# First weights on two queues, an earlier table load, more zero products, later waits for low halves, and new orders

### Which function is being tuned?

```python
x = x + _L0_attn_ref(_layernorm(x), wq, wk, wv, wo, w1, w2, w3, ln1_g, ln1_b, ln2_g, ln2_b)
x = x + _L0_ffn_ref(_layernorm(x), router_w, w1, w2)       # top 2 of 8 experts, silu
x = x + _L1_attn_ref(_layernorm(x), w_qkv, w_out, b_out)
x = x + _L1_ffn_ref(_layernorm(x), We, be, Wg, bg)          # top 2 of 8 experts, linear
```

### What does the change do?

The array `front` is cut into `front_k` (key weights and layer norm factors, loaded on SP's queue) and `front_q` (query and value weights, on ACT's queue), and the first rotation table moves from ACT's queue to SP's. ACT's `begin`, an exponential of one column that needs nothing but a constant, is its first step instead of its tenth. The zero products ahead of the turn, the projection and the spread are 16, 4 and 10 instead of 10, 2 and 8. In `moe_up`, `moe_down` and `expert` the wait for the low half stands ahead of the products that read it instead of ahead of all; `moe_down` runs its products in another order for that. The sum `h_plus_x` is a step of its own on POOL. All four lists are ordered anew; of them some lines are shown.

```diff
 PRODUCTS = ((0, 0), (0, 1), (1, 0))
+UP_PRODUCTS = ((0, 0), (1, 0), (0, 1))
...
-    warm(0) turn_half(0,0) warm(1) project(0,0) warm(2) spread(0,0,0) spread(0,0,1) spread(0,0,2) spread(0,0,3)
-    turn_half(0,1) v(0,0) max(0,0,0) max(0,0,1) max(0,0,2) max(0,0,3) project(0,1) max_rows(0,0) max(0,1,0) max(0,1,1)
...
+    warm(0) turn_half(0,0) warm(1) project(0,0) warm(2) spread(0,0,0) spread(0,0,1) spread(0,0,2) spread(0,0,3) v(0,0)
+    turn_half(0,1) max(0,0,0) max(0,0,1) max(0,0,2) max(0,0,3) max(0,1,0) project(0,1) max_rows(0,0) max(0,1,1)
+    max(0,1,2) exp(0,0,0) exp(0,0,1) exp(0,0,2) spread(0,1,0) spread(0,1,1) spread(0,1,2) max(0,1,3) pv(0,0,0) v(0,1)
...
-    features(0,0) high_k(0) high_q(0) rows_act(0,0,0) rows_act(0,0,2) rows_act(0,0,3) blocks_act(0,0,2) v_place(0,0)
-    features(0,1) begin high_k(1) max_rows(0,0) high_q(1) exp(0,0,0) exp(0,0,1) exp(0,0,2) rows_act(0,1,0)
...
+    begin features(0,0) high_k(0) high_q(0) rows_act(0,0,0) rows_act(0,0,2) rows_act(0,0,3) blocks_act(0,0,2)
+    features(0,1) v_place(0,0) max_rows(0,0) high_k(1) high_q(1) exp(0,0,0) exp(0,0,1) exp(0,0,2) rows_act(0,1,0)
...
-    moe_scale(1,1) moe_gate(1,4) moe_gate(1,5) low(0) moe_scale(1,2) moe_scale(1,3) moe_gate(1,6) moe_gate(1,7)
-    blocks_dve(1,0,0) moe_scale(1,4) moe_scale(1,5) rows_dve(1,0,1) moe_scale(1,6) moe_scale(1,7) half_stats(3,1)
...
+    moe_gate(1,4) moe_gate(1,5) moe_scale(1,2) low(0) moe_scale(1,3) moe_gate(1,6) moe_scale(1,4) moe_gate(1,7)
+    rows_dve(1,0,1) moe_scale(1,5) moe_scale(1,6) blocks_dve(1,0,0) moe_scale(1,7) half_stats(3,1) half_aggr(3,1)
...
-    begin clear_v rstd(0,0) base(0) rstd(0,1) blocks_pool(0,0,3) base(1) split_we(0) split_m2(0) blocks_pool(0,1,3)
-    split_m2(1) split_m2(2) rstd_tile(1,0) split_m2(3) rstd_tile(1,1) split_m1(0) split_m1(1) split_m1(2) rstd(2,0)
-    rstd_tile(1,2) split_m1(3) rstd_tile(1,3) hidden_low(0,0) hidden_low(0,1) split_we(1) hidden_low(0,2)
...
+    begin clear_v rstd(0,0) base(0) rstd(0,1) blocks_pool(0,0,3) base(1) split_m2(0) split_m2(1) split_m2(2)
+    blocks_pool(0,1,3) rstd_tile(1,0) h_plus_x(0) split_m1(0) split_m1(1) rstd_tile(1,1) h_plus_x(1) split_m1(2)
+    split_m1(3) split_m2(3) rstd_tile(1,2) rstd(2,0) rstd_tile(1,3) hidden_low(0,0) h_plus_x(2) h_plus_x(3)
+    hidden_low(0,1) hidden_low(0,2) hidden_low(0,3) rstd(2,1) hidden_low(0,4) hidden_low(0,5) hidden_low(0,6)
+    hidden_low(0,7) hidden_low(1,0) hidden_low(1,1) rstd(3,0) hidden_low(1,2) hidden_low(1,3) x2(0) hidden_low(1,4)
+    hidden_low(1,5) hidden_low(1,6) hidden_low(1,7) blocks_pool(1,0,3) rstd(3,1) blocks_pool(1,1,3) split_we(0)
+    split_we(1) bias_pair x2(1) rstd_tile(4,0) last_low(0) rstd_tile(4,1) joined(0,4) last_low(1) joined(0,5)
...
-        wq, wqs, wk, wks, wv, ln = cols("front", D, D, D, D, D, 4)
+        wk, wks, ln = cols("front_k", D, D, 4)
+        wq, wqs, wv = cols("front_q", D, D, D)
...
-        WARM = (10, 2, 8, 0, 0)
+        WARM = (16, 4, 10, 0, 0)
...
             sp.dma_start(xin[:, til(0)], x_v[:, til(0)]).then_inc(s_xin[0], 16)
-            load("front")
+            load("front_k")
+            load("rope0")
             load("small")
             load("masks")
...
-                pe.wait_ge(s_in["second" if L else "front"], 16)
+                pe.wait_ge(s_in["second" if L else "front_k"], 16)
...
                     pe.matmul(pair(5)[:, 0], wk, ft[:, tok(H)], start=True, stop=True)
                     pe.matmul(pair(5)[:, 1], wks, ft[:, tok(H)], start=True, stop=True).then_inc(s_kproj, 1)
+                    pe.wait_ge(s_in["front_q"], 16)
                     pe.matmul(pair(6)[:, 0], wq, ft[:, tok(H)], start=True, stop=True)
                     pe.matmul(pair(6)[:, 1], wqs, ft[:, tok(H)], start=True, stop=True).then_inc(s_qproj, 1)
...
                 if e == 0:
-                    pe.wait_ge(s_low3, done("moe_low", H))
+                    pe.wait_ge(s_f3, done("moe_features", H))
                 if u >= 2:
                     pe.wait_ge(s_hs, u - 1)
                 for m in range(2):
                     at = FE * e + P * m
-                    for n, (a, b) in enumerate(PRODUCTS):
+                    for n, (a, b) in enumerate(UP_PRODUCTS):
+                        if e == 0 and m == 0 and n == 2:
+                            pe.wait_ge(s_low3, done("moe_low", H))
                         mm = pe.matmul(pair(2 + u % 2)[:, m], m1p[:, a, at:at + P], fp3[:, b, tok(H)],
                                        start=(n == 0), stop=(n == 2))
...
-                pe.wait_ge(s_hlo, u + 1)
-                for j in range(2):
-                    for m in range(2):
-                        for n, (a, b) in enumerate(PRODUCTS):
+                pe.wait_ge(s_hhi, u + 1)
+                for n, (a, b) in enumerate(PRODUCTS):
+                    if n == 2:
+                        pe.wait_ge(s_hlo, u + 1)
+                    for j in range(2):
+                        for m in range(2):
                             mm = pe.matmul(bank(u % 2)[:, P * j:P * (j + 1)], hp[:, u % 2, a, m, P * j:P * (j + 1)],
-                                           m2p[:, b, 2 * e + m], start=(m == 0 and n == 0), stop=(m == 1 and n == 2))
+                                           m2p[:, b, 2 * e + m], start=(n == 0 and j == 0 and m == 0), stop=(n == 2 and m == 1),
+                                           skip_group_check=True)
...
                 if half == 0:
-                    pe.wait_ge(s_low5, done("last_low", j))
+                    pe.wait_ge(s_high5, j + 1)
...
                 for i, (a, w) in enumerate(PRODUCTS):
+                    if half == 0 and i == 2:
+                        pe.wait_ge(s_low5, done("last_low", j))
                     mm = pe.matmul(b, fp5[:, a, P * j:P * (j + 1)], wep[:, w, cols], start=False, stop=(i == 2))
...
             act.dma_start(IN["ident"][:], src["ident"]).then_inc(s_in["ident"], 16)
-            act.dma_start(IN["rope0"][:], src["rope0"]).then_inc(s_in["rope0"], 16)
+            act.dma_start(IN["front_q"][:], src["front_q"]).then_inc(s_in["front_q"], 16)
             act.dma_start(xin[:, til(1)], x_v[:, til(1)]).then_inc(s_xin[1], 16)
...
-                    act.wait_ge(s_in["front"], 16)
+                    act.wait_ge(s_in["front_k"], 16)
...
-                dve.wait_ge(s_xh, done("rstd_tile", 1, 2 * H + 1))
+                dve.wait_ge(s_xh, done("h_plus_x", 2 * H + 1))
...
-                if n == 1:
-                    pool.tensor_tensor(xh[:, J], xin[:, J], h0[:, J], ALU.add).then_inc(s_xh, 1)
+
+            def h_plus_x(J):
+                pool.wait_ge(s_res, done("tile_aggr", 1, J))
+                pool.tensor_tensor(xh[:, J], xin[:, J], h0[:, J], ALU.add).then_inc(s_xh, 1)
...
-        "front": side(i["L0_attn_wq"], i["L0_attn_wq"][:, swap], i["L0_attn_wk"], i["L0_attn_wk"][:, swap],
-                      by_place(i["L0_attn_wv"]), np.stack([i["L0_attn_ln1_g"], i["L0_attn_ln1_b"],
-                                                 i["L0_attn_ln2_g"], i["L0_attn_ln2_b"]], 1)),
+        "front_k": side(i["L0_attn_wk"], i["L0_attn_wk"][:, swap],
+                        np.stack([i["L0_attn_ln1_g"], i["L0_attn_ln1_b"], i["L0_attn_ln2_g"], i["L0_attn_ln2_b"]], 1)),
+        "front_q": side(i["L0_attn_wq"], i["L0_attn_wq"][:, swap], by_place(i["L0_attn_wv"])),
```

More of the change, by code:

```diff
@@ new lines @@
+    turn_half(0,1) max(0,0,0) max(0,0,1) max(0,0,2) max(0,0,3) max(0,1,0) project(0,1) max_rows(0,0) max(0,1,1)
+    max(0,1,2) exp(0,0,0) exp(0,0,1) exp(0,0,2) spread(0,1,0) spread(0,1,1) spread(0,1,2) max(0,1,3) pv(0,0,0) v(0,1)
+    max(0,1,4) pv(0,0,1) pv(0,0,2) max(0,1,5) spread(0,1,3) max(0,2,0) max_rows(0,1) max(0,2,1) max(0,2,2) exp(0,1,0)
+    exp(0,1,1) max(0,2,3) out(0,0) exp(0,1,2) exp(0,1,3) max(0,2,4) max(0,2,5) pv(0,1,0) pv(0,1,1) exp(0,1,4)
+    pv(0,1,2) max_rows(0,2) pv(0,1,3) pv(0,1,4) max(0,3,0) turn_tile(1,0) exp(0,2,0) exp(0,2,1) max(0,3,1) out(0,1)
@@ new lines @@
+    exp(0,2,2) exp(0,2,3) max(0,3,2) max(0,3,3) pv(0,2,0) pv(0,2,1) max(0,3,4) max(0,3,5) exp(0,2,4) turn_tile(1,1)
+    pv(0,2,2) pv(0,2,3) max_rows(0,3) pv(0,2,4) ffn_up(0,0) ffn_up(0,1) ffn_up(0,2) exp(0,3,0) exp(0,3,1) out(0,2)
+    exp(0,3,2) ffn_down(0) exp(0,3,3) exp(0,3,4) pv(0,3,0) pv(0,3,1) pv(0,3,2) pv(0,3,3) pv(0,3,4) turn_tile(1,2)
+    turn_half(2,0) out(0,3) moe_up(0,0) route_logits(0) moe_up(0,1) turn_tile(1,3) moe_up(0,2) ffn_up(1,0) ffn_up(1,1)
+    ffn_up(1,2) moe_up(0,3) moe_down(0,0) moe_down(0,1) ffn_down(1) moe_up(0,4) moe_up(0,5) moe_down(0,2)
@@ new lines @@
+    moe_down(0,3) moe_up(0,6) moe_up(0,7) turn_half(2,1) moe_down(0,4) moe_down(0,5) route_logits(1) moe_up(1,0)
+    moe_up(1,1) moe_down(0,6) moe_down(0,7) moe_up(1,2) moe_up(1,3) moe_down(1,0) moe_up(1,4) moe_down(1,1)
+    turn_half(3,0) moe_up(1,5) project(1,0) moe_down(1,2) moe_down(1,3) moe_up(1,6) moe_up(1,7) moe_down(1,4)
+    spread(1,0,0) spread(1,0,1) moe_down(1,5) spread(1,0,2) spread(1,0,3) moe_down(1,6) moe_down(1,7) max(1,0,0)
```

(59 more changed lines are left out.)

51 lines of the change are left out of this document (7 added, 44 removed).

### What does the profiler show before the change?

One profiled execution on the slowest core, in us unless ns is written; L12 is line 12 of the kernel. 1 busy time (PEld: TensorE's weight loads), 2 busy tenths in 40 slices (PEclk: granted clock), 3 DMA queues, 4 the chain that ended last, 5 costly groups with the idle time before them and its releaser, 6 DMA issues.

```text
span 152.8 us, 5442 instructions; the slowest of 8 cores (147.6 to 152.8 us)
## 1 busy us (share of the span) xinstructions
PE 129.9 (85%) x2246; PEld 88.9 (58%) x2246; DVE 112.9 (74%) x333; ACT 85.4 (56%) x193; POOL 82.8 (54%) x131
## 2 busy tenths in 40 slices
PE   6749776889999997899988792987999999999950
PEld 2235334475878885679777571734786775864310
DVE  0316879799694878699998889797978665487393
ACT  0042763799465463756766784857988545641420
POOL 6630299339959966498678469110078121522540
PEclk9999999599999999999999999599999999997796
DMA  6699940000000000000000000000000000000001
GB/s 95 172 287 334 306 185 0 4 6 0 9 4 4 0 4 4 0 0 0 4 2 0 4 0 0 4 0 0 6 4 4 4 4 2 4 17 0 0 17 34
DMA packets 2883, 5.84 MB, mean 38 GB/s; under 512 B 422, under 2 KB 1702, under 8 KB 2600
## 3 DMA queue, kind: packets, MB, share of 16 engines
q1 hardware_dynamic: 2012, 4.76, 9.8%
q10 hardware_dynamic: 848, 0.75, 2.5%
HBM read 5.25 MB, written 0.26 MB: 36 GB/s over the span
## 4 chain that ended last, share of the span: by engine, by line
PE 56%; DVE 18%; ACT 9%; issue 6%; DMA 4%; POOL 4%; DVEq 0%; SPq 0%; ACTq 0%
PE banks L599 6%; PE banks L623 6%; PE banks L560 5%; PE banks L626 5%; PE banks L762 5%; DMA in_front<-w_front 4%; POOL moe_hidden_pair L1263 3%; DVE k_blocks L993 3%; DVE acc L1129 2%; PE banks L669 2%; PE banks L604 2%; PE banks L572 2%; PE banks L760 2%; DVE moe_hidden L1118 2%; PE banks L507 2%
## 5 line engine op out<-in xcount | busy, mean ns | idle before, releaser
L1002 DVE TENSOR_REDUCE maxima<-banks 128x3 f32<-128x480 f32 (+2 forms) x44 | 25.7, 610 | 5.0 <-PE banks L572 3.9
L857 ACT ACTIVATE probs<-banks 128x512 f32<-128x512 f32 (+1 forms) x36 | 20.1, 585 | 10.7 <-PE banks L604 9.8
L1263 POOL TENSOR_TENSOR moe_hidden_pair<-moe_hidden,moe_hidden_pair 128x512 f16<-128x512 f32 x16 | 18.3, 1158 | 8.5 <-ACT moe_hidden_pair L788 8.5
L1239 POOL TENSOR_SCALAR k_blocks<-k_q_rows,in_small 96x256 f16<-96x256 f16 x16 | 7.8, 503 | 23.1 <-ACT k_q_rows L788 23.1
L560 PE MATMUL banks<-k_blocks,k_q_rows 96*32 96x480 f16 (+3 forms) x224 | 18.1, 328 | 1.8 <-DVE maxima L1002 1.6
L719 PE MATMUL banks<-m_pair,moe_hidden_pair 128*128 128x128 f16 x192 | 13.6, 227 | 3.5 <-DVE acc L1129 2.7
L623 PE MATMUL banks<-probs,v_blocks 128*32 128x128 f32 (+3 forms) x448 | 15.9, 237 | 0.0
L719 PEld LDWEIGHTS banks<-m_pair,moe_hidden_pair 128*128 128x128 f16 x192 | 11.9, 102 | 5.3 <-DVE acc L1129 3.8
L626 PE MATMUL banks<-probs,in_small 128*32 128x128 f32 (+3 forms) x304 | 15.0, 265 | 0.0
L599 PE MATMUL banks<-k_q_rows,k_blocks 100*128 100x128 f16 (+3 forms) x224 | 13.8, 200 | 1.2 <-ACT k_q_rows L788 1.0
L788 ACT ACTIVATE k_q_rows<-banks 96x512 f16<-96x512 f32 (+1 forms) x20 | 11.5, 587 | 5.7 <-PE banks L581 3.6
(11 more groups left out here) (163 smaller groups left out, 302.1 us busy)
## 6 DMA issues: line engine op xcount, KB each, us to landing
in_m<-w_m SPq DMA_DIRECT2D x2, 1024.0 KB, 13.7
in_dense<-w_dense SPq DMA_DIRECT2D x1, 612.0 KB, 11.3
in_rope<-w_rope ACTq DMA_DIRECT2D x2, 256.0 KB, 8.8
in_we<-w_we SPq DMA_DIRECT2D x1, 512.0 KB, 15.2
in_second<-w_second SPq DMA_DIRECT2D x1, 328.0 KB, 14.7
in_front<-w_front SPq DMA_DIRECT2D x1, 322.0 KB, 6.7
in_masks<-w_masks SPq DMA_DIRECT2D x1, 272.0 KB, 9.0
out_dram<-a SPq DMA_DIRECT2D x4, 64.0 KB, 1.5
```

The source lines that it names most:

```text
L857: act.activation(probs[:, n_fill % 3, 0:n], bank(2 + n_fill % 2)[:, 0:n], ACT.Exp, scale=SCALE).then_inc(s_exp, 1)
L1002: dve.tensor_reduce(mx[:, J, heads[0]:heads[0] + n], bank(n_fill % 2)[:, 0:wide * n].rearrange("p (a b) -> p a b", a=n), AX.X, ALU.max).th ...
L1263: pool.tensor_tensor(hp[:, u % 2, 1], hs[:, u % 2], hp[:, u % 2, 0], ALU.subtract).then_inc(s_hlo, 1)
```

### How long did it take before?

| | before |
|---|---|
| time, median of 3 runs (range) | 154.84 us (154.37 to 155.25) |
| the profiled execution, its own time | 154.7 us |
| its span on the slowest core, core 6 (all cores) | 152.8 us (147.6 to 152.8) |
| busy over the span: PE, DVE, ACT, POOL | 129.9, 112.9, 85.4, 82.8 us |
| PE busy in 0 to 10, 10 to 20, 20 to 30 us | 5.96, 8.83, 7.51 us |
| PE and DVE busy in 70 to 80 us | 9.45 and 9.92 us |
| PE and DVE busy in 80 to 90, 90 to 100 us | 8.43 and 8.86, 6.80 and 8.41 us |
| PE busy in 110 to 130, 130 to 140, 140 to 153 us | 20.0, 9.63, 7.04 us |
| chain that ended last: PE, DVE, ACT, issue, DMA, POOL | 56%, 18%, 9%, 6%, 4%, 4% |
| `front` (322 KB): issued, landed | at 1.22 us, 6.71 us later |
| first half of x (128 KB): landed | at 3.95 us |
| mean granted TensorE clock, cores 0 to 7 | 0.957 to 0.977 |

### What did the forecast say?

The prediction took the kernel at the start as bound by a chain of landings and short steps, not PE's volume. Its terms, -3 - 2 - 0.5 + 0.5 = -5 us, gave 149.8 us, range 146.5 to 153.3 us.

### Did it help?

Change in run time: -5.4%.

The changed kernel takes 146.63 us where the kernel before took 154.68 us in the same runs; the ratio is 0.9455 (95% interval 0.9401 to 0.9509). In a later round of runs the two took 146.59 and 153.97 us, a ratio of 0.9533 (0.9475 to 0.959). Times and ratios are those of executions in which neither four-core die was over 1% longer than the other at a lower clock and which lay within 1.5% of the kernel's fastest; where a median would contain others, the single times are named.

What follows compares the result with a forecast made beforehand.

Steps and rivals of the forecast that it cites:

- the two places that it named: The kernel's start, counted at 3 us, and the first expert stage, where 2 us were counted back.
- The table load and the landing of the first weights leave the path: Before the first projection: table load off the path, SP's queue bringing half as much first; features some 1.5 us earlier.
- Sixteen zero products last until about 8.0 us: Ahead of the first projection: zero products at 0.43 us each reach about 8.0 us, leaving PE hardly a gap.
- four products at the upper level save 1.7 us: First projection: its four products run 0.43 us apart instead of 0.85 us, saving 4 x 0.43 = 1.7 us.
- The start is worth 3 us: Kernel start: earlier features and four faster projection products together counted as 3 us.
- The copies behind the sums and the second products' earlier start are worth 2 us: First expert stage, 88 to 97 us: copies behind two more sums, `moe_down` starting without low half; 2 us of PE's stop back.
- The other later waits for low halves are worth 0.5 us: In `moe_up` and `expert`: the same waits, moved behind the first products, give 0.5 us.
- From 110 to 130 us PE is busy without a gap: Stretch from 110 to 130 us: PE has no gap, so nothing is gained there.
- the new orders cost 0.5 us in other gaps: On busy engines: new orders may open other gaps, for which 0.5 us was subtracted from the gain.

### Why the prediction missed the size

The forecast was 149.8 us, 5.0 us less; 8.05 us less was measured, 1.6 times as much, at the lower edge of the range of 146.5 to 153.3 us and, by the ratio, just below it (0.9455 of 154.84 us is 146.4 us). The direction and the two places that it named were right; a third one was priced at nothing. The main cause of the outcome is two moves of about equal size. The earlier start (first weights as two arrays on two queues, the ScalarE table loaded first, sixteen zero products) takes 3.85 us off the kernel before when it is put in alone (153.56 to 149.7 us). Moving VectorE's four copies of key blocks behind the expert sums is worth 3.54 us: put back ahead of three of the sums, with one gate step, in an otherwise changed kernel, they take it from 146.59 to 150.13 us.

- *The table load and the landing of the first weights leave the path, and the projection starts about 1.5 us earlier.* Right: it started at 8.7 us instead of 10.0 us on the slowest cores, and in the median at 8.3 instead of 9.4 us.
- *Sixteen zero products last until about 8.0 us, PE enters the projection with hardly a gap, and four products at the upper level save 1.7 us.* Right on the slowest cores for what happens there: the zeros ended at 7.72 us, the products came 0.43 us apart, and the projection ended at 10.6 instead of 13.6 us. That the longer run of zero products is what the upper level needs was half right. With 10, 2 and 8 zero products the changed kernel took 146.0 and 146.3 us in two executions, no more than with 16, 4 and 10, and seven of eight projections ran at the upper level; two further executions took 149.1 and 149.9 us, each with one late core. With sixteen all 48 profiled projections ran at the upper level. So by these counts the earlier projection brings most of it and the zero products some. The Trainium skill, "TensorE: Matmul & The Clock Gate", section "What's actually happening", says that the throttled state is the default and that activity releases it. This case agrees: the sixteen zeros took 6.54 us, 0.41 us each, and the four behind the turn 1.03 us, 0.26 us each.
- *The start is worth 3 us.* This is the first term that was mis-sized: 3.85 us. I took only what ends with the projection. There the median core is ahead by 2.4 us at the first spread of keys and queries; by the first turn of the expert stage, some 40 us later, it is ahead by 3.6 us. Before, the granted clock was below 1.00 between 10 and 40 us on seven of eight cores (0.72 in 10 to 20 us on one, 0.83 to 0.88 in 20 to 30 us on five), and with the earlier start put in alone it stayed at 1.00 on all eight. That this clock is the 1.2 us follows from the traces and from no run of its own. It did not all reach the changed kernel: there five of eight cores are at 0.83 in 20 to 30 us again. The rows of all cores were there to be read; I read one core.
- *The copies behind the sums and the second products' earlier start are worth 2 us.* The second mis-sized term: the place of the copies, behind three more sums and not two, is worth 3.54 us (measured together with the place of one gate step). I took the 3.02 us of the four copies as their cost, and as one that merely moves. It was a cost of their place: beside GpSimd's low halves they take 2.4 to 3.0 us, in their new place 1.00 us. PE's pause of 2.75 us was also followed by a lower clock, on the core that I read and on three others (0.83 in 90 to 100 us), and on the first of them 24 products took 2.37 us and not about 1.5; on the other four cores the same pause left the clock at 1.00. The pause weighs more than the clock: over the stage the eight cores differ by 0.8 us at most (38.9 to 39.7 us). The stage as a whole gained 2.2 us in the median of the cores, less than the copies' 3.5. With the copies put back it takes 40.4 us, where it took 39.1 us in the kernel before, so other parts of the new orders lose over 1 us there; one such loss is told in the last section.
- *The other later waits for low halves are worth 0.5 us.* Not confirmed, and no run separates them from the same wait in the second expert product. On the old orders all later waits together were no gain (151.4 us against 149.7 us without them). On the new ones the times leave them between nothing and 2.5 us, and the first expert stage is 1.1 us longer without them (38.1 against 37.0 us).
- *From 110 to 130 us PE is busy without a gap, so nothing comes there, and the new orders cost 0.5 us in other gaps.* The step failed on both sides. From the end of the first expert stage to the last product the median core takes 47.1 us instead of 48.8, 1.7 us less, while the first attention stage takes 1.5 us longer than under the old orders with the same start (0.6 us in the second profile of the changed kernel). On the four cores with a full clock in 90 to 100 us before, about 1.0 us of the gain is shorter pauses, ahead of 110 us: PE waited 0.43 and 0.98 us for ScalarE's key blocks right behind the expert stage, and now waits 0.24 us. The stretch that the forecast looked at was the wrong one. No run isolates the step that gives the 1.7 us. With the copies put back it is still there (46.8 us), and with the earlier waits most of it is (47.3 us), so it is other parts of the new orders.
- *The core that was read.* The forecast was made from the slowest core but priced as if its clock were every core's. The median core gained 5.6 us of span, near the forecast; the slowest gained 7.8 us. In the profiled execution before, the slowest core had caught three falls of the clock (0.85 in 20 to 30 us, 0.83 in 90 to 100 us, 0.98 in 130 to 140 us) and stood 2.7 us above the median core; the slowest of after stands 0.5 us above it.

### What carries over to other kernels?

Read the granted clock of every core in windows before pricing an early pause of PE: here pauses of 1.1 to 2.8 us ahead of the first products went with lower clocks up to 30 us later on seven of eight cores (the eighth paused 1.9 us and kept its clock), and the metric is the slowest core. Look at what GpSimd does in the same microseconds before taking a VectorE duration as given: four copies cost 3.0 us in one place and 1.0 us in another, and their place in one list was worth 2.4% of the kernel. Filler products can lose their worth once the weights land early: going back from 16, 4 and 10 to 10, 2 and 8 cost no time in two of four executions, and the other two leave it open.
